# Tokens by tile, query weight by chunk, tokens normalised on Pool, low key part in other banks, values of two batches in one product

### Which function is being tuned?

```python
n = layernorm(x)
q = n @ w_q.T; k = ctx @ w_k.T; v = ctx @ w_v.T      # 32 query heads, 8 key/value groups, head width 16
p = softmax(where(mask, q k^T / 4, finfo.min))       # 256 x 64 for each head
x = x + tanh(g_attn) * ((p v) @ w_out.T)
n = layernorm(x)
s = (n @ Wq_w.T) @ keys.T                            # 64 experts; softmax over the top 16 is the gate
x = x + tanh(g_ffn) * (((n @ A_w.T) * gate) @ B_w.T * 2)
```

### What was edited?

The first batch's tokens are loaded as two tiles, one from each of two issuing queues, and the query weight as four chunks over both queues; mask and key weight move to the other queue. Pool normalises the tokens (before: ACT, from a scale and a shift that Pool worked out). The low part of the keys is written to banks `ps_s[0]` and `ps_t[0]` (before: `ps_s[0]` and `ps_m[0]`, of which the latter takes the first queries), and ACT copies it out in place of DVE. The first batch's low key blocks are formed half on ACT, half on DVE. Pool forms the first high key blocks in two halves, each as soon as its half is there. The first scores wait for the halves that they read. DVE makes the mask operand ahead of the weight's low parts, and ACT takes two of the weight's four chunks after the tokens' high parts. The values of two batches are one product with 128 columns of context, where they were separate ones with 64; ACT puts them in place in four copies (before: one). The PE warm-up has 48 products (before: 64).

```diff
@@ -55,7 +55,7 @@
     SCALE = DH ** -0.5
     SCALING = 32 / 16
     BIG = 3.3895313892515355e38
-    WARM_UP = 64
+    WARM_UP = 48
     TAKEN = -3.0e38
     KB = 3 * HG
 
@@ -92,7 +92,6 @@
         ident_bf = sb("ident_bf", [P, P], bf16)
         head_of_four = sb("head_of_four", [P, HG])
         half = sb("half", [P, 2])
-        shift = sb("shift", [P, TB])
         neg_half = sb("neg_half", [P, TB])
         tanh_g = sb("tanh_g", [P, 2])
 
@@ -164,7 +163,7 @@
 
         q_bank = [ps_m[0], ps_t[1]]
         k_bank = [ps_s[1], ps_s[2], ps_m[1], ps_m[2]]
-        k_lo_bank = [ps_s[0], ps_m[0]]
+        k_lo_bank = [ps_s[0], ps_t[0]]
         pT_bank = [[ps_t[1], ps_t[0], ps_t[0], ps_t[1]], [ps_t[1], ps_t[0], ps_t[1], ps_t[0]]] * (B - 1) \
             + [[ps_t[1], ps_t[0], ps_s[1], ps_s[2]], [ps_t[1], ps_m[1], ps_s[1], ps_s[2]]]
         pT_bank[1] = [ps_t[1], ps_m[2], ps_t[1], ps_m[2]]
@@ -188,8 +187,9 @@
             return probs[:, t % 2, g0:g0 + 3:2, :]
 
 
-        x_in_s = [sem(f"x_loaded{b}") for b in range(B)]
-        wq_in_s = [sem(f"wq_loaded{j}") for j in range(2)]
+        x_first_s = [sem(f"x_first_loaded{t}") for t in range(TB)]
+        x_in_s = [None] + [sem(f"x_loaded{b}") for b in range(1, B)]
+        wq_in_s = [sem(f"wq_loaded{c}") for c in range(DC)]
         wo_in_s = sem("wo_loaded")
         aw_in_s, bw_in_s = ([sem(f"{n}_loaded{c}") for c in range(DC)] for n in ("aw", "bw"))
         ctx_in_s, wk_in_s, wv_in_s, mask_in_s, small_in_s = (
@@ -202,11 +202,13 @@
         wq_hi_ready, wq_lo_ready = sem("wq_hi_ready"), sem("wq_lo_ready")
         w_split = sem("w_split")
         k_ready, v_ready, m_ready = sem("k_ready"), sem("v_ready"), sem("m_ready")
-        k_hi_done, k_lo_done, v_done, m_hi_done, m_lo_done = (sem(n) for n in ("k_hi_done", "k_lo_done", "v_done", "m_hi_done", "m_lo_done"))
+        k_lo_done, v_done, m_hi_done, m_lo_done = (sem(n) for n in ("k_lo_done", "v_done", "m_hi_done", "m_lo_done"))
+        k_hi_done = [sem(f"k_hi_done{c2}") for c2 in range(2)]
         k_all_lo_done = sem("k_all_lo_done")
-        kb_done, kb_lo_first, vb_done = sem("kb_done"), sem("kb_lo_first_done"), sem("vb_done")
+        kb_done, vb_done = sem("kb_done"), sem("vb_done")
+        kb_lo_first = [sem(f"kb_lo_first_done{g2}") for g2 in range(2)]
         dve_step = sem("dve_step")
-        var_ready, rstd_ready = sem("var_ready"), sem("rstd_ready")
+        var_ready = sem("var_ready")
         xn_ready, xT_ready, xT_hi_done, xT_lo_done = (sem(n) for n in ("xn_ready", "xT_ready", "xT_hi_done", "xT_lo_done"))
         q_ready, q_hi_done, q_lo_done, q_mask_done = (sem(n) for n in ("q_ready", "q_hi_done", "q_lo_done", "q_mask_done"))
         s_ready, sub_done, exp_done = sem("scores_ready"), sem("sub_done"), sem("exp_done")
@@ -236,9 +238,12 @@
         def _(sp):
             xv = x_in.rearrange("b (t p) d -> p (b t) d", p=P)
             ov = out.rearrange("b (t p) d -> p (b t) d", p=P)
-            sp.dma_start(x[:, 0:TB, :], xv[:, 0:TB, :]).then_inc(x_in_s[0], 16)
-            for j in range(2):
-                sp.dma_start(wq[:, 2 * j:2 * j + 2, :], wqT_in[:, 2 * j:2 * j + 2, :]).then_inc(wq_in_s[j], 16)
+            sp.dma_start(x[:, 0:1, :], xv[:, 0:1, :]).then_inc(x_first_s[0], 16)
+            for h in range(2):
+                sp.dma_start(maskT[CT * h:CT * (h + 1), :], maskT_in).then_inc(mask_in_s, 16)
+            sp.dma_start(wk[:, :, :], wkT_in).then_inc(wk_in_s, 16)
+            for c in (0, 2):
+                sp.dma_start(wq[:, c, :], wqT_in[:, c, :]).then_inc(wq_in_s[c], 16)
             sp.dma_start(wr[:, :], wr_in).then_inc(small_in_s, 16)
             sp.dma_start(keysT[:, :], keysT_in).then_inc(small_in_s, 16)
             sp.dma_start(gates[:, 0:1], g_attn_in.partition_broadcast(P)).then_inc(small_in_s, 16)
@@ -291,13 +296,16 @@
                 then(pool.tensor_scalar(veps_, var, EPS, 0.0, ALU.add, ALU.add))
                 return pool.tensor_tensor(out_, veps_, neg_half[:, 0:veps_.shape[1]], ALU.pow)
 
-            def rstd_batch(b):
+            def normalise(b):
                 pool.wait_ge(var_ready, b + 1)
                 if b:
                     pool.wait_ge(xn_ready, TB * b)
                 then(inv_sqrt(rstd[:], veps[:], mv[:, :, 1]))
-                then(pool.tensor_tensor(shift[:], mv[:, :, 0], rstd[:], ALU.mult))
-                signal(pool.tensor_scalar(shift[:], shift[:], -1.0, 0.0, ALU.mult, ALU.add), rstd_ready, b + 1)
+                for t in range(TB):
+                    if b:
+                        pool.wait_ge(xT_ready, TB * (b - 1) + t + 1)
+                    pool.tensor_scalar(xn[:, t, :], x[:, TB * b + t, :], mv[:, t, 0:1], rstd[:, t:t + 1],
+                                       ALU.subtract, ALU.mult).then_inc(xn_ready, 1)
 
             def split_weight(hi, lo, loaded, n, of=range(DC)):
 
@@ -307,17 +315,24 @@
                     signal(pool.tensor_tensor(lo[:, c, 0:D], w_raw[:, c, :], hi[:, c, 0:D].bitcast(f32),
                                               ALU.subtract), w_split, DC * n + c + 1)
 
+            def first_keys():
+
+                for c2 in range(2):
+                    pool.wait_ge(k_hi_done[c2], 2)
+                    for hh in range(HG):
+                        signal(pool.tensor_scalar(kb_hi[:, 2 * c2:2 * c2 + 2, :, hh, :].rearrange("p c g s -> p (c g) s"),
+                                                  k_hi[:, 4 * c2:4 * c2 + 4, 0, :].bitcast(f32), head_of_four[:, hh:hh + 1],
+                                                  0.0, ALU.mult, ALU.add), kb_done, HG * c2 + hh + 1)
+
             def keys(b):
 
-
-                if b:
-                    pool.wait_ge(s_ready, SB * TB * b)
-                base = KB * b - (2 * HG if b else 0)
+                pool.wait_ge(s_ready, SB * TB * b)
+                base = KB * b - HG
                 for hh in range(HG):
                     signal(pool.tensor_scalar(kb_hi[:, :, :, hh, :].rearrange("p c g s -> p (c g) s"),
                                               k_hi[:, :, b, :].bitcast(f32), head_of_four[:, hh:hh + 1], 0.0,
                                               ALU.mult, ALU.add), kb_done, base + hh + 1)
-                for g2 in range(2 if b else 0):
+                for g2 in range(2):
                     rows = slice(CT * g2, CT * (g2 + 1))
                     for hh in range(HG):
                         signal(pool.tensor_scalar(kb_lo[rows, :, g2, hh, :], k_lo[rows, :, b, :].bitcast(f32),
@@ -332,7 +347,7 @@
                     signal(pool.tensor_scalar(vb[:, :, h, :], v[:, b, :, :], half[:, h:h + 1], 0.0,
                                               ALU.mult, ALU.add), vb_done, 2 * b + h + 1)
 
-            rstd_batch(0)
+            normalise(0)
 
             then(pool.memset(half[:], 1.0))
             then(pool.affine_select(out=half[:], in_=half[:], compare_op=ALU.is_ge, fill=0.0,
@@ -353,11 +368,10 @@
                 rows = slice(CT * (1 - g2), CT * (2 - g2))
                 signal(pool.tensor_scalar(kb_lo[rows, :, g2, :, :], ident[rows, rows].unsqueeze(1).unsqueeze(1)
                                           .to_broadcast([CT, DC, HG, CT]), 1.0, 0.0, ALU.mult, ALU.add), key_idents, g2 + 1)
-            pool.wait_ge(k_hi_done, DC)
-            keys(0)
-            rstd_batch(1)
+            first_keys()
+            normalise(1)
             split_weight(wo_hi, wo_lo, [wo_in_s] * DC, 0)
-            pool.wait_ge(v_done, 1)
+            pool.wait_ge(v_done, 4)
             values(0)
             split_weight(aw_hi, aw_lo, aw_in_s, 1, range(3))
             keys(1)
@@ -369,7 +383,7 @@
                 if s % TB == 1 and b + 1 < B:
                     values(b + 1)
                 if s % TB == 0 and b + 2 < B:
-                    rstd_batch(b + 2)
+                    normalise(b + 2)
                 pool.wait_ge(var2_ready, s + 1)
                 signal(inv_sqrt(rstd2[:], veps2[:], mv2[:, 1:2]), rstd2_ready, s + 1)
                 if s == 0:
@@ -378,10 +392,11 @@
 
         @block.scalar
         def _(act):
+            xv = x_in.rearrange("b (t p) d -> p (b t) d", p=P)
+            act.dma_start(x[:, 1:2, :], xv[:, 1:2, :]).then_inc(x_first_s[1], 16)
             act.dma_start(ctxT[:, :, :, :], ctxT_in).then_inc(ctx_in_s, 16)
-            act.dma_start(wk[:, :, :], wkT_in).then_inc(wk_in_s, 16)
-            for h in range(2):
-                act.dma_start(maskT[CT * h:CT * (h + 1), :], maskT_in).then_inc(mask_in_s, 16)
+            for c in (1, 3):
+                act.dma_start(wq[:, c, :], wqT_in[:, c, :]).then_inc(wq_in_s[c], 16)
             act.dma_start(wv[:, :, :], wvT_in).then_inc(wv_in_s, 16)
 
             def copy_hi(to, src, done):
@@ -390,15 +405,6 @@
 
             def flat(a):
                 return a.rearrange("p c n -> p (c n)")
-
-            def normalise(b):
-
-                act.wait_ge(rstd_ready, b + 1)
-                if b:
-                    act.wait_ge(xT_ready, TB * b)
```

(145 more changed lines are left out.)

### What does the profiler show before the change?

One profiled execution on the slowest core, in us unless ns is written; L12 is line 12 of the kernel. 1 busy time (PEld: TensorE's weight loads), 2 busy tenths in 40 slices (PEclk: granted clock), 3 DMA queues, 4 the chain that ended last, 5 costly groups with the idle time before them and its releaser, 6 DMA issues.

```text
span 194.7 us, 3646 instructions
## 1 busy us (share of the span) xinstructions
PE 172.8 (89%) x1372; PEld 151.9 (78%) x1372; DVE 157.1 (81%) x342; ACT 100.3 (51%) x181; POOL 68.5 (35%) x124
## 2 busy tenths in 40 slices
PE   5761999987978999999699999998999989999893
PEld 5751997886957988999579889997797878769771
DVE  0369747997698999999987999979879998847951
ACT  2091686757827653766366527853563376420310
POOL 7371787098889711840210117600101100011000
PEclk9996699999997999999999999999999999999999
DMA  5977013104010000100001001000010010001002
GB/s 179 351 295 271 0 43 119 57 32 127 11 42 12 0 3 0 54 3 0 0 0 57 2 0 57 0 0 3 0 56 3 0 56 0 3 0 54 3 0 108
DMA packets 4785, 9.74 MB, mean 50 GB/s; under 512 B 912, under 2 KB 912, under 8 KB 4640
## 3 DMA queue, kind: packets, MB, share of 16 engines
q1 hardware_dynamic: 4176, 8.43, 11.8%
q10 hardware_dynamic: 592, 1.08, 1.7%
HBM read 7.41 MB, written 2.10 MB: 49 GB/s over the span
## 4 chain that ended last, share of the span: by engine, by line
PE 54%; DVE 29%; ACT 5%; POOL 4%; issue 4%; DMA 3%; POOLq 0%; DVEq 0%; ACTq 0%
PE ps_m L228 9%; PE ps_m L229 8%; PE ps_m L230 8%; PE ps_t L1029 5%; PE ps_t L970 4%; DVE q_both L632 4%; PE ps_m L1044 3%; DVE probs L683 3%; DMA x<-in_x 3%; DVE smax L673 3%; PE ps_s L228 3%; ACT q_both L389 2%; PE ps_t L228 2%; PE ps_s L230 2%; PE ps_s L229 2%
## 5 line engine op out<-in xcount | busy, mean ns | idle before, releaser
L427 ACT ACTIVATE probs<-probs 128x512 f32<-128x512 f32 x32 | 20.3, 633 | 27.9 <-DVE probs L683 27.7
L291 POOL TENSOR_SCALAR veps<-mv 128x1 f32<-128x1 f32 (+1 forms) x12 | 2.7, 227 | 68.9 <-DVE mv L760 55.4
L683 DVE TENSOR_TENSOR probs<-ps_s,smax 128x512 f32<-128x512 f32 x32 | 22.0, 686 | 0.7
L673 DVE TENSOR_REDUCE smax<-ps_s 128x8 f32<-128x512 f32 x32 | 21.7, 677 | 0.8 <-PE ps_s L1012 0.8
L1011 PE MATMUL ps_s<-kb_hi,q_both 128*128 128x256 f32 x64 | 18.2, 313 | 4.1 <-DVE probs L683 3.8
L693 DVE TENSOR_REDUCE den<-probs 128x8 f32<-128x512 f32 x32 | 20.5, 678 | 0.9 <-ACT wk L440 0.8
L228 PE MATMUL ps_m<-aw_hi,x2T_hi 128*128 128x288 f32 x56 | 17.8, 318 | 0.8 <-DVE x2T_lo L632 0.8
L1011 PEld LDWEIGHTS ps_s<-kb_hi,q_both 128*128 128x128 f32 x64 | 12.1, 188 | 6.9 <-DVE probs L683 4.4
L229 PE MATMUL ps_m<-aw_lo,x2T_hi 128*128 128x288 f32 x56 | 17.0, 303 | 0.0
L230 PE MATMUL ps_m<-aw_hi,x2T_lo 128*128 128x288 f32 x56 | 16.9, 302 | 0.0
L1012 PE MATMUL ps_s<-kb_lo,q_mask 128*128 128x256 f32 x64 | 16.2, 281 | 0.0
(11 more groups left out here) (174 smaller groups left out, 523.1 us busy)
## 6 DMA issues: line engine op xcount, KB each, us to landing
x<-in_x SPq DMA_DIRECT2D x4, 512.0 KB, 10.6
out_x<-x SPq DMA_DIRECT2D x8, 256.0 KB, 2.0
wq<-in_wqT SPq DMA_DIRECT2D x2, 512.0 KB, 7.7
w_raw<-in_woT SPq DMA_DIRECT2D x1, 1024.0 KB, 11.2
w_raw<-in_aT SPq DMA_DIRECT2D x4, 256.0 KB, 3.1
w_raw<-in_bT SPq DMA_DIRECT2D x4, 256.0 KB, 3.1
ctxT<-in_ctxT ACTq DMA_DIRECT2D x1, 512.0 KB, 4.9
wk<-in_wkT ACTq DMA_DIRECT2D x1, 256.0 KB, 7.4
```

The lines of the kernel that those rows point to most:

```text
L427: act.activation(view, view, ACT.Exp).then_inc(exp_done, 1)
L673: dve.reduce_max(smax[:, j, :], score_bank[j][:].rearrange("p (h s) -> p h s", s=CT), AX.X) \
L683: dve.tensor_tensor(bank_probs(t, j).rearrange("p g (h s) -> p g h s", s=CT), score_bank[j][:].rearrange("p (g h s) -> p g h s", g=2, s=CT ...
```

### How fast was the old version?

| | before |
|---|---|
| median of 3 runs | 196.84 us (196.42 to 197.59) |
| the profiled execution's own time | 196.43 us |
| its span | 194.7 us |
| busy: PE, DVE, ACT, Pool | 172.8, 157.1, 100.3, 68.5 us |
| PE busy, 0 to 19.6 us | 10.72 us |
| PE busy, 19.6 to 30 us | 10.11 us, at a granted clock of 0.83 of full speed |
| PE busy, 62 to 180 us | 113.5 of 118 us |

### What happened to the run time?

Slower: a run takes 2.8% more time than it did.

| | before | after |
|---|---|---|
| median | 197.03 us (196.42 to 197.59, 4 runs) | 202.58 us (201.66 to 203.64, 4 runs) |
| ratio of after to before | | 1.0284, 95% interval 1.0224 to 1.0344 |
| profiled execution and its span | 196.43, 194.7 us | 203.64, 201.9 us |
| busy: PE, DVE, ACT, Pool | 172.8, 157.1, 100.3, 68.5 us | 172.1, 156.4, 94.8, 85.1 us |
| first scores' product starts | 30.04 us | 24.40 us |

(rstd2 is the root that Pool works out for a tile's second normalisation. The median before is that of four runs, one more than ahead of the prediction.) The profiled execution after is the slowest of its four, 1.1 us above their median. In the experiments two of four executions of one kernel, the one before with Pool's normalisation alone, ran in a slower state of the chip (204.13 and 204.45 us, at a lower granted clock) and are left out.

What follows compares the result with a forecast made beforehand. PE was taken to bound the kernel from 62 us on and to be held up before the first scores. Gains of 5 and 0.5 less 0.9 made about 4.6 us less: 192.3 us, range 189.5 to 195.6.

Steps and rivals of the forecast that it cites:

- The start: Up to the first scores: needing only the first query half and its splits, they start near 25 us, a gain of 5.
- the keys' copy: Before the queries: the k_all copy ends near 10.8 us, not 13.3, as two weight copies no longer stand before it.
- the price of a tile on Pool: Pool's normalisation: a tile takes about 0.62 us, the price of Pool's weight copy of the same shape.
- how many tiles stand on the path: Batch 2, ahead of rstd2, the second normalisation's root: two tiles less 0.4 us of shift operations cost about 0.9 us.
- The rest of the sum: Gains apart from Pool normalising: 5 us at the start and 0.5 from fewer, fuller value products.
- Pool's term: Pool normalising batch 2 ahead of the root the next tokens wait on: about 0.9 us lost.
- the value products: Products of the values: fewer, fuller ones give up to 1 us, entered in the sum as 0.5.
- The forecast's reason for keeping the gain: From 62 us on: PE is busy 28 of every 30 us, so time won before the first scores is mostly kept.
- The strongest way to end slower: PE runs all queries at 0.21 us, Pool's work delays expert weights and rstd2: 198.5 us; slower by over 0.5%: 0.05.

### Why was the prediction wrong?

The main cause: Pool normalises each tile with a subtraction of the mean and a multiplication, and that operation takes 2.08 us for 128 x 512 f32 (the forecast had 0.62), in a stretch where Pool's own list sets the pace. With normalisation alone put back on ACT the changed kernel took 193.09 us against 196.46 before; with add of a negated mean in place of the subtraction, still on Pool, 195.41; as changed it took 202.58. With Pool's normalisation as the only change the kernel before took 201.1 us, a ratio of 1.0235.

- **The start, forecast at 5 us won, was right in sum by luck: two of its parts were wrong in opposite directions.** The first scores were put near 25 us and came at 24.40. But the keys' copy was to be over near 10.8 us, and ended at 14.08, later than before: its weight now stands behind the mask on the other queue, PE waits 3.3 us for it and starts at 9.92 us, not 8.79, and the eight key products take 3.75 us, not 1.96, at the 1.2 GHz level (granted clock 0.50 from 9.9 to 13.7 us; before, 1.00 from 8.7 to 10.8). Whether the longer wait or the fewer warm-up products lowered that clock no run separates. The queries began at 16.91 us, not 13.5. What made up for it: they ran at 0.12 us each from the first product, at the 2.4 GHz level (granted clock 1.00 from 16.9 to 23.5 us), where the forecast had the first ones wait for the weight's low parts and the rest take 0.21 or 0.12 us each. And three low parts of the weight took 1.89 us together instead of 1.02 us each.
- **The step that failed is the price of a tile on Pool, 0.62 us, taken from Pool's weight copy of the same shape.** Both read one f32 tensor and write one, and the copy multiplies by 1 and adds 0. The normalisation subtracts the mean and multiplies, and took 2.08 us. With mean and root applied by multiply and add, or by add and multiply, it took 0.76 us. So the shape and the type fix the price only together with the operation. A row with the same operation stood in the trace of before, but on DVE, where the second normalisation takes 0.6 us: that price did not carry over to Pool.
- **The second step that failed is how many tiles stand on the path: two (batch 2), at a cost of 0.9 us.** The forecast had the path from the first scores run through DVE's softmax and Pool join it at 56.62 us only. After the change the chain of waits runs through Pool from 25 to 62 us: Pool normalised batch 1 in that stretch as well, and batch 3 ahead of the third tile's root, six tiles instead of two. Before, Pool sat idle 5.76 us until the values were copied, and that looked like room. The faster start takes that room away: with normalisation on ACT, Pool idles 0.40 us there and is the limit from 25 us to its root at 54.29. With negated mean and add on Pool that root comes at 57.29, 3.0 us later; its four tiles take 3.0 us, and a start 0.7 us later is about made up by idle time used and a small operation saved. So even at the cheap price normalising on Pool costs about 2 us of the time, and not 0.9: 195.41 less 193.09 is 2.3 us on two chips, and the ratios to the kernel before, 0.9919 and 0.9837, make it 1.6.
- **The rest of the sum was too large.** Without Pool's term it had 5.5 us less: 5 won at the start and mostly kept, and 0.5 for the value products. With normalisation on ACT the measured gain is 3.4 us (ratio 0.9837), 4.1 between the profiled executions. Of the 5.9 us won at the first scores there, 4.0 reach the first tile's root, since Pool is now the limit there: it saves 5.4 us of idle time, but begins 1.5 us later (24.78 against 23.32), as DVE takes the next tokens' statistics later. What the value products give by themselves was not run, so their 0.5 us stay open. The forecast's reason for keeping the gain, a PE that is busy 28 of every 30 us from 62 us on (28.9 by the table of before: 113.5 of 118), says nothing of the stretch before 62 us, where these 1.9 us were lost.
- **The strongest way to end slower, given as 198.5 us, named Pool's extra work but rested on slow queries.** The queries were not slow. The clock did fall, to 0.50 in 54 to 60 us, after PE had waited for Pool. It is not the cause of the loss: executions of the changed kernel with a mean granted clock of 0.954 to 0.957 took 201.7 to 202.7 us, those with the negated mean added at 0.953 to 0.954 took 195.8 to 196.3, and one with normalisation on ACT at 0.956 took 193.5.

The Trainium skill bears on the price. GPSIMD Engine Reference, section "4.1 Engine selection", says of elementwise add, mul or max that with one tensor as input it runs at roughly line rate. Pool's 0.76 us for multiply and add, against the 0.55 us (median) that DVE takes for the second normalisation of a tile of the same size, agrees roughly. The row does not name subtraction, and the 2.01 us for subtracting a row scalar are far from it. The same page, section "3.1 Elementwise — side-by-side cycle accounting", gives 768 ns predicted and 769 ns measured for 512 elements of a tight loop, as a best case. The 0.76 us are close to that, but Pool's 0.69 us (multiply, add 0) and 0.62 us (copy) lie below it, and the measurement decides.

### What carries over to other kernels?

Before moving an operation to Pool, find its price there for the very operation, not for the shape: a subtraction of a row scalar cost 2.0 us where an addition or multiplication cost 0.7 to 0.8, and adding the negated scalar removed the difference. Then ask whether the receiving engine's idle time is still there once the change has made the start faster; 5.76 us of it had shrunk to 0.40. And count every instance of the moved work that stands in the engine's list ahead of a result that others wait for.

### What did the runs show of the hardware?

On Pool, a tensor with row scalars, 128 x 512, f32 in and out: subtract and multiply 2.08 us, subtract and add 0 2.01 us, multiply and add 0 0.69 us, multiply and add 0.76 us, add and multiply 0.76 us. Pool's subtraction of one whole tensor from another, in the weight splits (f32 in, fp32r out), took 1.27 us, less than that of a row scalar. On DVE subtract and multiply took 0.55 us (median). Why the form with a row scalar is slow on Pool no run here shows; a subtraction as the second step, or of a constant, was not run on Pool.
